# A ViT block on one core: the embedding's copy moved to VectorE, filler matmuls on TensorE, and another order of VectorE's work

## The edit

The copy of the embedding out of `tokacc` goes from ScalarE to VectorE, where it stands ahead of the angle step of the call's last pair of units. TensorE gets filler matmuls (`idle`, 128x192, into a PSUM buffer that nobody reads): one after the transposes of `h`, one ahead of the second pair of scores of group 1, and four and seven around the first batch's transposes. The transposes of the late maxima (`maxima_rows(1, ...)`) come after group 0 rather than group 1. On VectorE the last `normalise` of the batch before goes from behind the second pair of units to the head of the call; the angle steps of the second pair all follow at once where the call is not the first; `spreads` and `picked` run after both units of their pair, and the copy of the logits becomes a part of its own (`given`). At the start, batch 1's first four embedding slots come after the first call's two v units.

```diff
--- before.py
+++ after.py
@@ -135,8 +135,10 @@
 
 
 H_AT = 0
+FILLED_SCORES = (1, 1)
+FILLS_H = 1
 QK_STEPS = {2: 0, 3: 1, 5: 2}
-LATE_ROWS_AT = 1
+LATE_ROWS_AT = 0
 EMBED_AT = NPV - B_SLOTS
 
 
@@ -554,6 +556,12 @@
                 fraction(bt, e)
                 size(bt, e)
 
+            def embedding_leaves(bt):
+                dve.wait_ge(feat_free, bt * SLOTS_F + SLOTS_F + RING_F)
+                if not is_first(bt):
+                    dve.wait_ge(hres_in, bt)
+                nc.vector.tensor_copy(h[:, :, :], tokacc[:, :, 0:D]).then_inc(h_in, 1)
+
             def transposed(bt):
 
                 dve.wait_ge(hT_full, bt + 1)
@@ -642,11 +650,14 @@
                     step(nc.vector.tensor_scalar(dst[:, :], dst[:, :], float(SEQ), None, ALU.add))
 
 
-                def picked():
+                def given():
 
                     p = filled_up(dve, i, tail_unit(j, i, 2))
                     nc.vector.tensor_copy(lg[:, :, :], p[:, 0, 0:TILES * E].rearrange("p (t e) -> p t e", e=E)
                                           ).then_inc(left[place(i, tail_unit(j, i, 2))[0]], 1)
+
+                def picked():
+
                     has_left(dve, i, tail_unit(j, i, 2))
                     dve.sem_inc(alone, 1)
                     for t in range(TILES):
@@ -695,15 +706,16 @@
                     after_step()
                     dve.sem_inc(z_in, 1)
 
-                return residual, spreads, normed, turned, scaled, picked, placed
+                return residual, spreads, normed, turned, scaled, given, picked, placed
 
             def attention(i, bt, nxt):
 
                 if not is_first(i):
-                    residual, spreads, normed, turned, scaled, picked, placed = tail(i - 1, i)
+                    residual, spreads, normed, turned, scaled, given, picked, placed = tail(i - 1, i)
+                    normalise(i - 1, QUADS - 1)
                 later, behind = [], []
                 for g, two, some in twos(i):
-                    coming, later = later, []
+                    coming, later, after = later, [], []
                     for kind, u in two:
                         if kind == "a":
                             j, t = u // TILES, u % TILES
@@ -713,21 +725,21 @@
                             nc.vector.tensor_reduce(mx[x][:, t, k:k + n + 1:n], p[:, :, :], AX.X, ALU.max, negate=True
                                                     ).then_inc(left[place(i, unit(i, ("a", u)))[0]], 1)
                         elif kind == "t":
-                            (residual, turned, picked, placed)[u]()
-                            if u == 0:
-                                spreads()
+                            (residual, turned, given, placed)[u]()
+                            if u == 0 or u == 2:
+                                after.append((spreads, None, picked)[u])
                             if u < 2:
                                 later.append((normed, scaled)[u])
-                    for part in coming:
+                    for part in after + coming:
                         part()
+                    if bt is not None and g == len(units_of(i)) // 2 - 1:
+                        embedding_leaves(bt)
                     steps = behind + steps_made(g, some)
-                    now, behind = (steps[:1], steps[1:]) if g < 2 else (steps, [])
+                    now, behind = (steps[:1], steps[1:]) if g == 0 or g == 1 and is_first(i) else (steps, [])
                     for e in now:
                         which, step = step_of(bt, nxt, e + 1)
                         if which is not None:
                             angle(which, step)
-                    if g == 1 and not is_first(i):
-                        normalise(i - 1, QUADS - 1)
                 if bt is not None:
                     transposed(bt)
                     rest(bt, 0)
@@ -993,9 +1005,11 @@
             nc.vector.tensor_tensor(wql[:, :, 2 * D:3 * D], wq_raw[:, :, 2 * D:3 * D], wqh[:, :, 2 * D:3 * D].bitcast(F32),
                                     ALU.subtract).then_inc(preset, 1)
             dve.wait_ge(preset, PRESETS)
-            for e in range(3):
+            for e in range(2):
                 angle(1, e)
+            embedding_leaves(0)
             transposed(0)
+            angle(1, 2)
             for g in range(QUADS):
                 rest(0, g)
             fraction(1, 3)
@@ -1039,14 +1053,6 @@
                     turns(*ahead)
                 if made[0] is not None:
                     features(*made)
-
-            def embedding_leaves(bt):
-                act.wait_ge(feat_free, bt * SLOTS_F + SLOTS_F + RING_F)
-                if not isinstance(bt, int):
-                    act.wait_ge(hres_in, bt)
-                elif bt > 0:
-                    act.wait_ge(hres_in, bt)
-                nc.scalar.activation(h[:, :, :], tokacc[:, :, 0:D], ACT.Copy).then_inc(h_in, 1)
 
             def squares(j):
 
@@ -1080,9 +1086,6 @@
                     if ("a", 19) in two:
                         act.wait_ge(mrow_full, i + 1)
                         nc.scalar.activation(mrow[0][0:2 * EARLY, :], psM[0:2 * EARLY, :], ACT.Copy).then_inc(mrow_in, 1)
-                if bt is not None:
-                    embedding_leaves(bt)
-
                 def leave(q):
                     act.wait_ge(pr_free, i * NPV + TILES * (q + 1) + 2)
                     nc.scalar.activation(osb[:, q, :], psO, ACT.Copy).then_inc(osb_in, 1)
@@ -1192,7 +1195,6 @@
                     nc.scalar.activation(wqh[:, :, 2 * D:3 * D], wq_raw[:, :, 2 * D:3 * D], ACT.Copy).then_inc(parts_in, 1)
             make(1, None, 0)
             make(1, None, 1)
-            embedding_leaves(0)
             for g in range(QUADS):
                 high_part(0, g)
             turns(1, 3)
@@ -1223,6 +1225,11 @@
                                                 stop=(slot == SLOTS_F - 1), skip_group_check=True)
                 last.then_inc(feat_free, 1)
 
+
+            def idle(count):
+                for _ in range(count):
+                    nc.tensor.matmul(psO[:, 0:D], ident, wp[:, 0, :], start=True, stop=True)
+
             def pair_free(i, u):
                 p, n = place(i, u)
                 pe.wait_ge(left[p], n + 1)
@@ -1319,6 +1326,9 @@
                             first_pass(i, x)
                         else:
                             tail[x](i - 1, i)
+                    if g == 0 and is_first(i):
+                        for slot in range(B_SLOTS):
+                            embed(bt, slot)
                     if ("a", 19) in two:
                         has_left(pe, i, unit(i, ("a", TILES * EARLY - 2)))
                         has_left(pe, i, unit(i, ("a", TILES * EARLY - 1)))
@@ -1343,6 +1353,8 @@
                     if n == 2 * TILES:
                         pe.wait_ge(mrow_spread[1], 32 * (i + 1))
                     for s in range(2):
+                        if (n, s) == FILLED_SCORES and bt is not None:
+                            idle(1)
                         j = 2 * (n // TILES) + s
                         p = pair_free(i, b_unit(i, n, s))
                         for m in range(2):
@@ -1353,6 +1365,9 @@
                     if n == H_AT and bt is not None:
                         pe.wait_ge(h_in, bt + 1)
                         transposes(h, hraw, hT_full)
+                        if not is_first(i):
+                            pe.wait_ge(osb_in, i * QUADS)
+                        idle(FILLS_H)
                     if n in QK_STEPS and bt is not None:
                         products(bt, QK_STEPS[n])
                     if n == LATE_ROWS_AT:
@@ -1472,11 +1487,6 @@
                                 last = nc.tensor.matmul(p[:, m, jj * QCOLS:(jj + 1) * QCOLS], kx[at, 2 * q + jj, t * P:(t + 1) * P],
                                                         qx[at, 2 * q + jj, hf * QCOLS:(hf + 1) * QCOLS], start=True, stop=True)
                         last.then_inc(full, 1)
-
-
-                def idle(count):
-                    for _ in range(count):
-                        nc.tensor.matmul(psO[:, 0:D], ident, wp[:, 0, :], start=True, stop=True)
 
                 def turn(*half):
                     if half == (LAST - 1,):
@@ -1562,12 +1572,12 @@
             pe.wait_ge(parts_in, 1)
             pe.wait_ge(const_in, 16)
             pe.wait_ge(preset, PRESETS)
+            idle(4)
             pe.wait_ge(h_in, 1)
             transposes(h, hraw, hT_full)
+            idle(7)
             for g in range(QUADS):
                 products(0, g)
-            for slot in range(B_SLOTS):
-                embed(1, slot)
             attention(0, 1, 2)
             with pe.Fori(1, BATCHES - 2) as i:
                 attention(i, i + 1, i + 2)
```

## The program it belongs to

```python
def reference(x, freq_bands, W, w_qkv, b_qkv, w_proj, b_proj, gate_w, w13, w2, norm_w):
    # x is (8, 3, 512, 192) float32
    xb = 2.0 * jnp.pi * x[..., None] * freq_bands              # 6 bands
    feat = jnp.concatenate([jnp.sin(xb), jnp.cos(xb)], axis=-1).reshape(8, 512, -1)   # after a move of axes
    h = feat @ W.T                                             # (8, 512, 192), contraction over 6912
    q, k, v = split(h @ w_qkv.T + b_qkv)                       # 12 heads of 16
    a = softmax(q @ k.T * 16 ** -0.5) @ v
    h = layernorm(h + a @ w_proj.T + b_proj)
    # mixture of experts: 8 experts, top 2, capacity 1280, hidden 512
    logits = h @ gate_w.T
    w, e = top_2(softmax(logits)), normalised
    z = rmsnorm(2 h) * norm_w[e]
    y = h + (silu(z @ w1[e].T) * (z @ w3[e].T)) @ w2[e].T
    return layernorm(h + sum over the 2 experts of w * y)
```

## Where the time went without the edit

| | |
|---|---|
| measured, 3 runs | 1430.66 us median (1428.27 to 1432.7) |
| the profiled execution's own time | 1430.32 us |
| its span in the profile | 1428.5 us, mean granted clock 0.964 |
| TensorE matmuls | 1327.4 us busy (93%) |
| VectorE | 917.8 us busy (64%) |
| ScalarE | 803.8 us busy (56%) |
| chain that ended last | PE 75%, DVE 11%, ACT 6%, issue 4% |

### Its profile

How to read it: one execution, slowest core, us unless ns; L and a number is a source line. 1 busy time by engine, 2 the same in 40 slices (tenths; PEclk the granted TensorE clock), 3 DMA queues, 4 the chain that set the end, 5 groups by cost and what they waited for, 6 DMA issues and landing times.

```text
span 1428.5 us, 24404 instructions
## 1 busy us (share of the span) xinstructions
PE 1327.4 (93%) x8638; PEld 1104.7 (77%) x8638; DVE 917.8 (64%) x1615; ACT 803.8 (56%) x1207; POOL 289.9 (20%) x326
## 2 busy tenths in 40 slices
PE   7989999999999999999999999998988999999990
PEld 7979848875885788488668847874568999999990
DVE  7336645863784587458548745856874677677764
ACT  6635475556547644664574475536354666666653
POOL 0000000130022004001300310033054344344344
PEclk9989989999999999999999999999898999999996
DMA  7722002011101201120121112003015555455336
GB/s 264 220 38 44 23 18 53 13 46 47 46 6 58 51 22 45 38 54 0 45 57 35 40 29 50 4 24 76 10 73 195 111 113 101 93 109 117 58 49 187
DMA packets 84818, 95.11 MB, mean 67 GB/s; under 512 B 24061, under 2 KB 67765, under 8 KB 83722
## 3 DMA queue, kind: packets, MB, share of 16 engines
q1 hardware_dynamic: 66378, 76.20, 19.0%
q0 software_dynamic: 15584, 15.81, 6.9%
q10 hardware_dynamic: 2784, 2.18, 0.5%
HBM read 46.21 MB, written 28.85 MB: 53 GB/s over the span
## 4 chain that ended last, share of the span: by engine, by line
PE 75%; DVE 11%; ACT 6%; issue 4%; DMA 1%; ACTq 1%; POOL 0%; DVEq 0%; POOLq 0%; SPq 0%
PE tokacc L1221 33%; PE psG L1905 13%; PE side L1337 4%; PE psY L1915 4%; ACT pr L1096 4%; PE pair L1309 3%; PE pair L1350 3%; PE tokacc L1282 3%; DVE mx L713 3%; PE psY L1919 2%; PE psT L1890 2%; PE pair L1243 2%; PE pair L1297 2%; DVE early L532 2%; DVE den L579 1%
## 5 line engine op out<-in xcount | busy, mean ns | idle before, releaser
L1221 PE MATMUL tokacc<-wk,early 128*128 128x192 f32 x3456 | 598.4, 331 | 11.9 <-ACT early L1031 10.4
L1221 PEld LDWEIGHTS tokacc<-wk,early 128*128 128x128 f32 x3456 | 561.7, 191 | 48.6 <-issue 34.5
L713 DVE TENSOR_REDUCE mx<-pair 128x2 f32<-128x1024 f32 x168 | 198.1, 1218 | 69.1 <-PE pair L1309 65.8
L1020 ACT ACTIVATE early<-early,fb 128x1024 int32<-128x1024 f32 x96 | 109.8, 1144 | 164.6 <-PE tokacc L1221 164.6
L1096 ACT ACTIVATE pr<-pair 128x1024 f32<-128x1024 f32 x168 | 161.4, 1045 | 67.8 <-PE pair L1350 67.7
L532 DVE SCALAR_TENSOR_TENSOR early<-early,fb 128x1024 f32<-128x1024 f32 x96 | 122.7, 1278 | 115.4 <-ACT early L1020 114.7
L1905 PE MATMUL psG<-zz,w13h 128*128 128x256 f32 x960 | 168.7, 283 | 0.0
L2163 POOL DMA_INDIRECT token_sums<-ysb,zin x80 | 130.3, 1629 | 180.9 <-DVE ysb L2073 134.9
L1031 ACT ACTIVATE early<-early 128x1024 f32<-128x1024 f32 x112 | 113.6, 1014 | 60.8 <-DVE early L549 60.7
L1905 PEld LDWEIGHTS psG<-zz,w13h 128*128 128x128 f32 x960 | 136.2, 189 | 0.0
L1905 PE MATMUL psG<-zz,w13l 128*128 128x256 f32 x640 | 128.0, 281 | 0.0
(11 more groups left out here) (259 smaller groups left out, 1677.3 us busy)
## 6 DMA issues: line engine op xcount, KB each, us to landing
early<-in_x SPq DMA_DIRECT2D x16, 512.0 KB, 3.7
slot_rows<-pr SPq DMA_DIRECT2D x4, 1940.0 KB, 21.4
zin<-slot_rows SPq DMA_DIRECT2D x40, 194.0 KB, 2.4
early<-in_w SPq DMA_DIRECT2D x4, 1536.0 KB, 7.0
w13r<-in_w SPq DMA_DIRECT2D x4, 1536.0 KB, 7.1
wk<-in_wtok SPq DMA_DIRECT2D x9, 576.0 KB, 9.7
qx<-high SPq DMA_DIRECT2D x156, 32.0 KB, 2.0
kx<-high SPq DMA_DIRECT2D x156, 32.0 KB, 2.0
```

Source lines behind the costliest of these rows:

```text
L713: nc.vector.tensor_reduce(mx[x][:, t, k:k + n + 1:n], p[:, :, :], AX.X, ALU.max, negate=True).then_inc(left[place(i, unit(i, ("a", u)))[0] ...
L1020: nc.scalar.activation(feat[:, a, :].bitcast(I32), xt[:, c:c + 2, :].rearrange("p c n -> p (c n)"), ACT.Copy, scale=fb[:, f:f + 1]).then_i ...
L1221: last = nc.tensor.matmul(tokacc[:, t, 0:D], feat[:, slot % RING_F, m * SEQ + t * P:m * SEQ + (t + 1) * P], wk[:, kt, :], start=(slot == 0 ...
```

## Expected

TensorE was taken to set the pace, losing short stops and then clock. Clock 21 us, exponentials 7 us, VectorE's normalise 8 us and start 3 us sum to 39 us, so 1392 us, range 1374 to 1418 us.

## On the chip

Change in run time: -3.0%.

The changed kernel takes 1388.52 us (median of 4 runs, 1386.3 to 1389.21) against 1431.68 us before, measured beside it. The ratio is 0.9697 with a 95% interval of 0.9673 to 0.9722: about 43 us less. The prediction said 1392 us, within 1374 to 1418.

The account below looks back on a forecast made before the run.

Parts of the forecast that it names:

- TensorE sets the pace, and loses time by short stops and by its clock: In the stretch the change touches, TensorE is busy nearly always; it loses a short stop, then a slow clock.
- The clock gives back 3 us in each of seven calls, 21 us: Behind each embedding: the clock stays up, giving back 0.5 and 2.5 us in two windows, 21 us over seven calls.
- The earlier exponentials give about 7 us: End of each embedding: with the copy off ScalarE the table load begins some 0.8 us earlier; about 1 us a call.
- The fillers hold the clock together with the transposes: Behind each embedding: the late maxima's transposes and a filler go into the hole, and the clock is expected to stay up.
- VectorE's order gives 8 us: Before the projection: the last normalise at the call's head frees VectorE; 8 us of TensorE's 10.1 us of waiting.
- The start gives 3 us: At the start, clock 0.59 and 0.73 in two windows loses 2.05 and 1.35 us; fillers save 3 us.
- The way to the other side: After each embedding: VectorE delays the split, TensorE stops 2 us or more, clock falls; about 1440 us; slower: chance 0.07.

## Review

### Why the prediction was right in its sum and wrong in its parts

**The main cause.** The kernel is about 43 us faster because TensorE loses two things less, of about the same size. First, VectorE no longer keeps it waiting in the first half of each call. With VectorE's old order put back into the changed kernel, the time rose from 1388.52 to 1409.71 us, 21.2 us, with the clock untouched; the new order alone in the kernel before took it from 1430.43 to 1403.96 us, with 22.8 us of the profiled gain in the first halves of the calls and 6.7 us from a clock that happened to fall in three calls instead of five. Second, the hole behind each embedding is closed. With the old order kept and only the copy, the fillers, the moved transposes and the new start in place, the kernel still was 20.7 us faster than before, and in its profile the clock never fell behind an embedding, where it had fallen in five of seven calls.

**TensorE sets the pace, and loses time by short stops and by its clock.** That held. What the changed kernel gained was TensorE's time: its waits for VectorE's maxima in the calls (10.1 and 8.1 us) are gone, its waits for the exponentials in them went from 19.5 to 7.9 us, and its mean clock from 0.964 to 0.978.

**The clock gives back 3 us in each of seven calls, 21 us.** The size for one call was right, the number of calls was not. The clock fell in five of seven calls of the kernel before; by the stretch from the embedding's transposes to the next v products, 43.8 us with the fall and 40.73 us without, four of the falls cost 3.0 to 3.1 us and the first 4.3 us, 16.5 us in all. I had taken one call's windows for all seven; the windows behind the other embeddings were there to be read.

**The earlier exponentials give about 7 us.** The size was right: the stretch from the embedding's transposes to the next v products, where its clock stays up, went from 40.73 to 39.67 us, and the seven give 7.1 us. But this is not the copy's doing alone. With the copy back on ScalarE and the rest kept, the seven stretches were 4.4 us longer, and with VectorE's copy the first halves are 1.6 us longer, a term that I left out.

**The fillers hold the clock together with the transposes.** This step failed. Without the fillers of the calls the clock stayed up behind all seven embeddings, and the seven stretches were 2.0 us shorter. With neither fillers nor moved transposes, only the copy on VectorE, it stayed up too. What closes the hole is that the first exponential begins 0.12 us before the embedding's transposes (548.79 against 548.91 us) and not 1.26 us after them, in a middle call, so that the next scores find their buffer free, or nearly: with neither fillers nor moved transposes the stop of 1.25 us came down to 0.37 us in the five middle calls and to 0.76 and 0.85 us in the first and the last. In the first and the last call of the changed kernel this exponential still begins about 0.75 us after the transposes (183.42 against 182.67 us in the first), and there it is the moved transposes and the filler that keep TensorE busy. With the copy on ScalarE the fillers may matter: the clock fell in one of seven calls without them and in none with them. One profile of each is thin ground for more than that.

**VectorE's order gives 8 us.** This was the largest miss: it gives 21.2 us. I counted only the wait of the projection, 10.1 us in six calls. The list of waits also had 8.1 us at the first-pass scores, up to 1.1 us each, where VectorE did the layer norm's statistics and the choice of experts (538.39 to 541.5 us in a middle call) ahead of the maximum that frees the scores' buffer. The new order takes the pair's maximum first. Together the two rows are 18.2 us; the remaining 3 us are time that the rows of waits don't show, and what each edit of the order gives by itself was not measured.

**The start gives 3 us.** It gave nothing that can be seen: the second embedding's transposes began at 182.67 us against 182.33, and in five other kernels with the same fillers at the start between 181.72 and 183.90 us. The fillers did keep the clock at 1.00 where it had been 0.59 and 0.73. TensorE then reached the first scores sooner, at about 111.7 us, but these need q and k spread by DMA, and it stood for 2.9 us until 114.58 us. That is 1.5 us earlier than the 116.07 us of before; but behind this stop the clock was 0.66 in the next 5 us, a loss of 1.7 us. The gain ahead of the DMA became a wait and a slow clock.

**The way to the other side, that VectorE's copy and angle step delay the split of the transposed embedding past the next products.** It did not come about: in a middle call the second part of the split was done at 553.25 us, and the first products of q and k began at 553.71 us with no stop before them.

That the sum came out within 4 us was luck: a term that was 13 us too small stood against a clock term 4.5 us too large and a start that gave nothing where 3 us were counted.

The Trainium skill's page "TensorE: Matmul & The Clock Gate", Part 1, says that activity releases a throttled default state and that the chip's activity window runs freely, so that where work lies in it varies between runs. The traces fit this but do not show the window: the same stops cost the clock in five of seven calls of the kernel before and in three of seven with VectorE's new order alone. Behind these embeddings no single stop was longer than 1.3 us.

The Trainium skill's page "ScalarE: Activation LUTs", section "What ACT_TABLE_LOAD costs", gives 1283 ns for the load itself and about 2.66 us for a switch with the drain that goes with it. The trace agrees on the load, with 1.28 us, but not on the whole: ScalarE's copy ended at 569.35 us, the load began at 569.37 us, and the next exponential began right at its end (569.37 + 1.28 = 570.65, against 570.66 us), so the switch took 1.31 us.

### What to carry to other kernels

When TensorE's clock falls behind a short stop, look for what the stop waits for before adding fillers: here a copy of 0.81 us ahead of a table load made the stop, and moving it off that engine was enough in the profile of it. Read every row of the bound engine's waits, not the one that the diff names: the short waits, 1.1 us at the longest, came to 8.1 us beside the 10.1 us of the long ones. Take the windows behind each repetition, since a clock that falls in one call may stay up in the next, and compare stretches of the trace rather than totals when the kernels' ends differ by more than the effect.

### What the runs showed that was not expected

- The same work with the same hole does not always cost the clock: in the kernel with only VectorE's new order, TensorE stood for 1.26 us behind the embedding's transposes in every call; at 430.55 us the clock fell to 0.50, and in the next call, at 557.46 us, it stayed at 1.00. Why a given call falls was not settled.
- Shorter stops went with fewer falls. With 1.25 or 1.26 us and then about 0.4 us behind the transposes the clock fell in five and in three calls of seven, with 0.82 and 0.41 us in one, with 0.49 us (ScalarE's copy, moved transposes and fillers) in none, and with VectorE's copy, where the longest was 0.85 us, in none.
- The part behind the last v products took from 437.3 to 444.8 us in the profiled runs. The difference lies in the last attention call and the work up to the expert stage's first matmul: 98.6 us without fillers (late transposes moved), 100.2 us in the changed kernel, 104.7 us with ScalarE's copy and the fillers, 105.4 us with the old order; the rest took 338.5 to 339.1 us in all. Most of it goes with the clock: over that stretch the mean granted clock was 0.90, 0.86, 0.82 and 0.82. With the copy on VectorE alone it took 105.9 us at 0.86, with a wait of 4.4 us for a DMA (`zin`) that was 2.2 us in the kernel without fillers that has the late transposes moved. Why the clock differs there was not settled. This hides differences of a few us: the kernels without fillers, one with the late transposes moved and one with them where they were, differ by 5.8 us in their medians, but by only 1.2 us in the seven second halves.
- A copy of 128x768 from PSUM took VectorE 0.96 us and ScalarE 0.81 us. Either engine was waiting for it, and began it 0.04 us after the end that the profile gives for the embedding's last matmul.
